# A causal mask in transposed scores: added by a TensorE matmul, or a minimum on VectorE after the exponential

## The diff under test

The third matmul into bankST is left out, with its operands. After the exponential, VectorE takes the minimum of the first 197 columns of p32 and a tile that is 0 where the key is later than the query and 3e38 elsewhere, in place, in a new step "cap". ScalarE's rounding (p1) now waits for that step instead of for the exponential. All three tables of places are new; of them the diff below shows the line with the steps of a head.

```diff
--- before.py
+++ after.py
...
-HEAD_AT = {"score": 2.024, "smax": 1.876, "st": 22.084, "exp": 22.495, "p1": 23.434, "p2": 23.638, "pv": 24.893}
+HEAD_AT = {"cap": 22.596, "score": 1.959, "smax": 2.185, "st": 22.004, "exp": 22.477, "p1": 23.476, "p2": 23.422, "pv": 24.832}
...
-        eyeb = sb("eyeb", [P, P], BF16)
...
-        keymask = sb("keymask", [P, TOK], BF16)
+        keycap = sb("keycap", [P, TOK])
...
+        s_cap = sem("p_capped")
...
@@ -472,9 +474,7 @@
                 pe.matmul(bankST[:, 0:TAIL], kst[b][:, k0 + P:k0 + 2 * P], qst[b][:, at, q0 + P:q0 + TOK],
                           start=True, stop=False, skip_group_check=True)
                 pe.matmul(bankST[:, TAIL:PCOLS], kst[b][:, k0:k0 + P], qst[b][:, at, q0:q0 + TOK],
-                          start=False, stop=False, skip_group_check=True)
-                pe.matmul(bankST[:, 0:TOK], eyeb[:, :], keymask[:, :], start=False, stop=True,
-                          skip_group_check=True).then_inc(fullST, 1)
+                          start=False, stop=True, skip_group_check=True).then_inc(fullST, 1)
 
             def pv(p, b, n):
                 img, h = n // HEADS, n % HEADS
@@ -664,7 +664,7 @@
 
                 if due(N_ST * p + n - 1):
                     act.wait_ge(s_pv, N_ST * p + n - 1)
-                act.wait_ge(freeST, N_ST * p + n + 1)
+                act.wait_ge(s_cap, N_ST * p + n + 1)
                 act.activation(p1[:, n % 2, 0:PCOLS], p32[:, n % 2, :], ACT.Copy).then_inc(s_p1, 1)
 
             def ot_out(p, b, img):
@@ -704,9 +704,8 @@
             dve.memset(mv1[:, :, :], 1.0)
             dve.memset(mv2[:, :, :], 1.0)
             dve.wait_ge(s_wc, 16 * len(constants))
-            dve.tensor_copy(eyeb[:, :], eyef[:, :])
-            dve.tensor_copy(keymask[:, 0:TAIL], keymaskf[:, 0:TAIL])
-            dve.tensor_copy(keymask[:, TAIL:], keymaskf)
+            dve.tensor_copy(keycap[:, 0:TAIL], keycapf[:, 0:TAIL])
+            dve.tensor_copy(keycap[:, TAIL:], keycapf)
             dve.tensor_copy(hrows[:, :, :], hrowsf)
             dve.tensor_copy(hcols[:, :, :], hcolsf)
             for h in hA:
@@ -778,6 +777,10 @@
             def part2(p, b, n):
                 dve.wait_ge(s_p1, N_ST * p + n + 1)
                 dve.tensor_tensor(p2[:, n % 2, 0:PCOLS], p32[:, n % 2, :], p1[:, n % 2, 0:PCOLS], ALU.subtract).then_inc(s_p2, 1)
+
+            def cap(p, b, n):
+                dve.wait_ge(freeST, N_ST * p + n + 1)
+                dve.tensor_tensor(p32[:, n % 2, 0:TOK], p32[:, n % 2, 0:TOK], keycap[:, :], ALU.min).then_inc(s_cap, 1)
 
             def heads_out(p, b, g):
 
@@ -819,7 +822,7 @@
                     dve.scalar_tensor_tensor(out=cn[:, m, :], in0=cn[:, m, :], scalar=1.0 / STEPS, in1=h1[:, m, :],
                                              op0=ALU.mult, op1=ALU.add).then_inc(s_ow, 1)
 
-            run(dve, {
+            run(dve, {"cap": cap,
                 "stats1": lambda p, b, k: stats(p, k, bankA, fullA, N_A, st1, mv1, s_bn1, s_ag1),
                 "silu_qk": silu_qk, "silu_v": silu_v, "recip": gate, "q_hat": q_hat,
                 "rest_q": split_q, "smax": score_max, "max_rest": max_out, "p2": part2, "o": heads_out,
@@ -939,8 +942,8 @@
-    key_mask = np.zeros((P, P), f)
-    key_mask[i > j] = NEG
+    key_cap = np.full((P, P), CAP, f)
+    key_cap[i > j] = 0
```

More of the change, by code:

```diff
@@ L44 @@
 NEG = -1e30
+CAP = 3e38
 LN_EPS = 1e-5
@@ L110 @@
 STEPS_AT = {
[L111 to L156, removed]
@@ L157 @@
-    "ffn2_mm": (81.228, 81.802, 82.102, 83.068, 84.047, 86.031, 88.324, 89.053),
-    "spikes": (83.787, 83.936, 85.256, 85.703, 87.077, 88.855, 89.018, 89.054, 89.793, 90.190, 90.493, 90.541),
-    "store": (90.387,),
-}
-HEAD_AT = {"score": 2.024, "smax": 1.876, "st": 22.084, "exp": 22.495, "p1": 23.434, "p2": 23.638, "pv": 24.893}
-GROUP_AT = {"o": 28.435, "o_div": 30.450}
-MAX_AT = {"max_mm": 17.564, "max1": 17.503, "max_rest": 17.013, "max2": 18.428, "max3": 17.303, "max_rows": 10.828}
+    "load_x": (-47.711,),
@@ new lines @@
+    "embed_mm": (-35.197, -35.156, -34.897, -33.468, -31.814, -30.255),
+    "embed_out": (-33.647, -30.085),
+    "turn1_mm": (-30.064, -30.059),
+    "stats1": (-29.827, -29.749),
+    "rstd1": (-29.798,),
+    "apply1": (-24.772, -23.861, -23.166, -22.813),
+    "back1_mm": (-22.676, -22.404),
+    "back1_out": (-22.478, -22.419),
+    "qk_mm": (-21.108, -20.498, -20.125, -18.523),
+    "tanh_qk": (-21.335, -20.523, -19.044, -17.909),
+    "silu_qk": (-20.852, -19.937, -18.627, -18.069),
+    "square": (-19.801, -18.952, -17.844, -17.210),
@@ new lines @@
+    "norm_mm": (-16.933,),
+    "norm_out": (-16.201,),
+    "over_norm": (-19.803, -17.603, -17.251, -16.925, -15.901, -15.798, -15.571, -14.713, -13.875, -13.471,
+        -11.334),
+    "recip": (-9.409,),
+    "gate": (-11.252,),
+    "g_mm": (-8.145, -8.055, -7.872, -7.573),
+    "q_hat": (-8.171, -7.897, -7.706, -7.258),
+    "part0_q": (-6.957, -6.948, -6.733, -6.065),
+    "rest_q": (-7.650, -7.586, -6.094, -6.035),
+    "part1_q": (-6.835, -5.960, -5.443, -4.637),
+    "part2_q": (-6.378, -6.276, -6.153, -5.872),
@@ new lines @@
+    "restack": (-3.629, -3.602, -1.432, -1.187, -0.770, 2.436),
+    "v_mm": (-6.670, -5.572, -5.322, -4.351),
+    "tanh_v": (-6.509, -4.957, -4.928, -3.548),
+    "silu_v": (-6.096, -5.218, -5.197, -4.474),
+    "part0_v": (-4.238, -3.713, -2.988, 0.469),
+    "rest_v": (-4.100, -3.993, -3.592, -2.995),
+    "part1_v": (-3.181, -0.363, 3.922, 22.195),
+    "part2_v": (5.506, 18.025, 21.232, 22.783),
+    "ot_mm": (42.585, 57.486),
+    "ot_out": (43.198, 57.828),
+    "wo_mm": (58.252, 59.507),
@@ new lines @@
+    "residual": (59.357, 59.378),
+    "turn2_mm": (60.445, 60.763),
+    "stats2": (59.920, 60.112),
+    "rstd2": (60.321,),
+    "apply2": (64.843, 65.099, 65.291, 66.348),
+    "back2_mm": (66.256, 66.267),
+    "back2_out": (66.527, 67.111),
+    "ffn1_mm": (67.058, 68.227, 69.557, 71.396, 72.829, 73.294, 76.550, 78.183),
+    "relu": (69.133, 70.164, 71.795, 72.746, 73.694, 74.634, 77.357, 79.029),
+    "square_relu": (67.095, 69.287, 70.252, 73.248, 74.276, 74.787, 74.912, 75.350),
+    "ffn2_mm": (80.842, 81.222, 81.811, 83.646, 84.781, 86.590, 88.406, 89.217),
@@ L167, in order @@
+    "spikes": (84.064, 84.533, 85.267, 85.970, 86.535, 87.019, 89.382, 89.636, 90.041, 90.334, 90.467, 90.795),
+    "store": (103.607,),
+}
+HEAD_AT = {"cap": 22.596, "score": 1.959, "smax": 2.185, "st": 22.004, "exp": 22.477, "p1": 23.476, "p2": 23.422, "pv": 24.832}
+GROUP_AT = {"o": 28.255, "o_div": 28.510}
+MAX_AT = {"max_mm": 17.805, "max1": 18.334, "max_rest": 17.795, "max2": 18.457, "max3": 17.237, "max_rows": 27.539}
 def order():
@@ L181, in program @@
 def program(nc, x_t, w_tok, b_tok, cls, w_qk, w_v, w_o, w_fc, w_proj, q_scale, k_scale,
-            eye, row_mask, key_mask, head_rows, head_cols, out_t):
+            eye, row_mask, key_cap, head_rows, head_cols, out_t):
     thresholds = spike_thresholds()
@@ L254, in program @@
         hcolsf = hs[0:2 * HEADS, 4:8, 0:P]
-        keymaskf = hs[:, 0, P:2 * P]
+        keycapf = hs[:, 0, P:2 * P]
         bankA = [psum("bankA0"), psum("bankA1")]
@@ L289, in program @@
         constants = [(eyef[:, :], eye), (clsT[:, :], cls), (hrowsf, head_rows), (hcolsf, head_cols),
-                     (keymaskf, key_mask), (qsc[:, :], q_scale), (ksc[:, :], k_scale)]
+                     (keycapf, key_cap), (qsc[:, :], q_scale), (ksc[:, :], k_scale)]
         weights = [(wqk[:, :, :], w_qk), (wv[:, :, :], w_v), (rowmask[:, :], row_mask), (wo[:, :, :], w_o),
@@ L971 @@
         "row_mask": row_mask,
-        "key_mask": key_mask,
+        "key_cap": key_cap,
         "head_rows": head_rows,
```

## The computation

```python
q_dir = q / (r_q + EPS)
k_dir = k / (r_k + EPS)
scores = jnp.einsum('bhnd,bhmd->bhnm', q_dir, k_dir)
scores = scores * (r_q * sq) * (jnp.swapaxes(r_k, -2, -1) * sk)
mask = jnp.tril(jnp.ones((N, N), dtype=bool))
scores = jnp.where(mask, scores, -jnp.inf)
probs = jax.nn.softmax(scores, axis=-1)
out = jnp.einsum('bhnm,bhmd->bhnd', probs, v)
```

## The kernel as it stood

| | |
|---|---|
| time, median of 3 runs | 2465.04 us (2458.21 to 2466.79) |
| time of the profiled execution | 2467.99 us, span 2466.2 us |
| TensorE matmuls | busy 2214.9 us, 90% of the span |
| chain of waits | TensorE 72% of the span, VectorE 18%, ScalarE 3% |
| VectorE | busy 1873.3 us, 76% |
| ScalarE | busy 1540.6 us, 62% |
| GpSimd | busy 1270.1 us, 52% |
| granted TensorE clock, mean | 0.941 of full speed |

### One profiled run, no edit

One profiled execution on the slowest core, in us unless ns is written; L12 is line 12 of the kernel. 1 busy time (PEld: TensorE's weight loads), 2 busy tenths in 40 slices (PEclk: granted clock), 3 DMA queues, 4 the chain that ended last, 5 costly groups with the idle time before them and its releaser, 6 DMA issues.

```text
span 2466.2 us, 53081 instructions
## 1 busy us (share of the span) xinstructions
PE 2214.9 (90%) x17024; PEld 1433.1 (58%) x17024; DVE 1873.3 (76%) x7225; ACT 1540.6 (62%) x3873; POOL 1270.1 (52%) x2372
## 2 busy tenths in 40 slices
PE   4579999999999999999999999999999999999886
PEld 2356655656665555666566666556566556566553
DVE  3477888877788877778887778888778788777863
ACT  2367666666766666766666676666676666667651
POOL 2345455555546555545555555545564555555431
PEclk7679999999999999999999999999999999999898
DMA  3222222112222212222211222221222221122200
GB/s 113 60 61 61 67 67 61 36 40 67 67 67 67 45 36 55 67 67 68 67 27 42 67 67 68 68 43 41 53 67 67 68 67 35 34 68 47 48 9 14
DMA packets 73476, 138.08 MB, mean 56 GB/s; under 512 B 14064, under 2 KB 64240, under 8 KB 68848
## 3 DMA queue, kind: packets, MB, share of 16 engines
q1 hardware_dynamic: 73200, 134.69, 22.2%
HBM read 43.07 MB, written 12.91 MB: 23 GB/s over the span
## 4 chain that ended last, share of the span: by engine, by line
PE 72%; DVE 18%; ACT 3%; POOL 2%; issue 2%; DMA 1%; SPq 1%; DVEq 0%; POOLq 0%; ACTq 0%
PE bankC L528 14%; PE bankC L539 12%; PE bankA L369 10%; PE bankA L408 7%; DVE th L745 3%; PE bankA L418 3%; PE bankS L451 3%; DVE cn L814 3%; DVE bankS L770 3%; PE bankC L517 2%; PE bankST L476 2%; PE bankA L437 2%; PE bankST L474 2%; PE bankS L449 2%; DVE p L780 2%
## 5 line engine op out<-in xcount | busy, mean ns | idle before, releaser
L661 ACT ACTIVATE p<-bankST 128x266 f32<-128x266 f32 x1024 | 397.9, 389 | 332.9 <-PE bankST L476 209.2
L668 ACT ACTIVATE p<-p 128x266 f16<-128x266 f32 x1024 | 434.4, 424 | 213.4 <-PE bankO L498 190.8
L780 DVE TENSOR_TENSOR p<-p 128x266 f16<-128x266 f32 x1024 | 515.9, 504 | 32.8 <-ACT p L668 32.2
L766 DVE CUSTOM_DVE_ANT_0 bankS<-bankS,rowmask 69x69 f32<-69x69 f32 x1024 | 234.6, 229 | 278.7 <-PE bankS L451 273.7
L539 PE MATMUL bankC<-hs,wproj 128*128 128x394 f32 x1024 | 432.1, 549 | 1.6 <-POOL hs L911 1.6
L770 DVE CUSTOM_DVE_ANT_0 bankS<-bankS,rowmask 128x197 f32<-128x197 f32 x1024 | 408.4, 399 | 0.0
L528 PE MATMUL bankC<-l2T,wfc 128*128 128x394 f32 x1024 | 400.2, 514 | 4.9 <-ACT l2T L582 0.7
L911 POOL TENSOR_TENSOR hs<-rr 128x394 f32<-128x394 f32 x256 | 220.4, 866 | 303.3 <-ACT rr L681 303.3
L369 PE MATMUL bankA<-x_sb,wtok 128*128 128x392 f32 x768 | 287.7, 499 | 9.4 <-DMA btok<-b_tok 8.3
L895 POOL TENSOR_TENSOR part<-th,part 128x394 bf16<-128x394 f32 x128 | 124.7, 984 | 295.6 <-ACT part L643 295.6
L451 PE MATMUL bankS<-kst,qst 96*128 96x197 bf16 x1024 | 261.1, 255 | 0.0
(11 more groups left out here) (111 smaller groups left out, 5715.7 us busy)
## 6 DMA issues: line engine op xcount, KB each, us to landing
qst<-part SPq DMA_DIRECT2D x192, 197.0 KB, 4.8
kst<-part SPq DMA_DIRECT2D x192, 197.0 KB, 5.2
x_sb<-x_t SPq DMA_DIRECT2D x32, 1176.0 KB, 6.0
out_t<-cn SPq DMA_DIRECT2D x32, 394.0 KB, 6.6
qst<-mp SPq DMA_DIRECT2D x192, 6.2 KB, 2.8
wfc<-w_fc SPq DMA_DIRECT2D x1, 1024.0 KB, 7.3
wproj<-w_proj SPq DMA_DIRECT2D x1, 1024.0 KB, 9.3
wtok<-w_tok SPq DMA_DIRECT2D x1, 768.0 KB, 4.2
```

The lines of the kernel that those rows point to most:

```text
L661: act.activation(p32[:, n % 2, :], bankST[:, 0:PCOLS], ACT.Exp).then_inc(freeST, 1)
L668: act.activation(p1[:, n % 2, 0:PCOLS], p32[:, n % 2, :], ACT.Copy).then_inc(s_p1, 1)
L780: dve.tensor_tensor(p2[:, n % 2, 0:PCOLS], p32[:, n % 2, :], p1[:, n % 2, 0:PCOLS], ALU.subtract).then_inc(s_p2, 1)
```

## On the chip

Run time went up by 8.1%.

| | before | after |
|---|---|---|
| time, median of 4 runs each | 2465.91 us | 2666.61 us (2664.48 to 2667.01) |
| ratio | | 1.0815, 95% interval 1.0785 to 1.0844 |
| span of the profiled execution | 2466.2 us | 2665.1 us |
| TensorE matmuls, busy | 2214.9 us (90%) | 2212.8 us (83%) |
| VectorE, busy | 1873.3 us (76%) | 2364.6 us (89%) |

The change makes the kernel 8% slower, by 201 us. First the page of the kernel after: busy time, the chain of waits by engine and then by line, and its costliest groups (busy us, mean ns of one | idle time of the engine ahead of them, and who ended most of it).

The account below looks back on a forecast made before the run. The prediction took VectorE as the new bound: 69.7 us of work plus 4.6 us idle make 74.3 us per pair, 2.3 us more, so 32 pairs give +74 us: 2540 us, range 2440 to 2620 us.

Parts of the forecast that it names:

- VectorE would set the pace: Per pair of images (32 heads), VectorE's 69.7 us of work against 69.1 us TensorE would allow; the bound moves to VectorE.
- the mask matmul: One TensorE matmul per head goes, starting 0.09 us after the one ahead: 2.9 us per pair, 92 us in 1024 heads.
- I estimate 0.38 us for each: New VectorE operation on 128x197 elements per head, priced from the 505 and 399 ns operations: 12.2 us per pair, 390 us.
- the same sum: VectorE per pair: 57.5 us busy before plus 12.2 us of new operations plus 4.6 us idle, about 74.3 us.
- The size of a pair: The 32 heads of two images: 72 us before, 74.3 us forecast, 2.3 us more; 32 pairs give +74 us.
- 4.6 us of idle time: VectorE's idle time taken to stay per pair, out of 6.4 us that is not waiting for scores.
- waits for scores would be filled: Over half of VectorE's idle time, 24.2 us in 216 us or 8.1 us per pair, can be filled.
- fixed orders: TensorE and VectorE both work in a fixed order and neither has slack any more; no size given.
- ScalarE waits for it: The new step lengthens the path from exponential to product by a pass through VectorE's queue; no separate size given.
- The way to the other side: VectorE absorbs the minimum entirely in idle time and TensorE keeps its gain: 2465 - 92 = 2373 us; faster had chance 0.12.

## Looking back

### Why the prediction was wrong

The prediction said 2540 us in a range of 2440 to 2620; it was 2666.6. Slower was right, and so was that VectorE would set the pace: it is idle only 5.5 us of a pair's 78. The size of the loss was not: 201 us where 74 were forecast.

**The main cause.** The minimum on VectorE costs 175 us: with it taken out of the changed kernel, and nothing in its place, the kernel took 2491.8 us instead of 2666.6. Over half of that hangs on GpSimd: with GpSimd's large operations cut to 4 columns, adding the same minimum cost only 78 us (from 2426.7 to 2504.7 us). A minimum took 355 ns where no GpSimd record overlapped it and 637 ns where one did, and with GpSimd small TensorE's wait for VectorE got 61 us shorter, its wait for GpSimd only 10 us. So collisions with GpSimd make up most of that part; the exact share isn't shown. The other two parts of the 201 us are the new order of steps, +72 us (2537.4 us for the new order with the old mask, against 2465), and the mask matmul, -46 us (2537.4 to 2491.8 us): 72 - 46 + 175 = 201. These shares hold for this path; the order is worth -83 us once the minimum is there, so they don't add up in every sequence.

**The step that failed: the price of one minimum, "I estimate 0.38 us for each".** It took 527 ns on average. 0.38 us is about right for one that GpSimd leaves alone: 355 ns where no GpSimd record overlaps it, 378 ns on average with small GpSimd operations. But where a GpSimd record overlaps it, it took 637 ns, and up to 2.2 us. The 0.15 us that were missing are 4.7 us per pair, 150 us in all, of VectorE's records. With 527 ns in its place the same sum gives 57.5 + 16.9 + 4.6 = 79.0 us per pair, 1 us more than measured. The estimate was placed a little under the 128x197 operation on bankS (399 ns), which reads one operand from PSUM, and that form isn't touched by GpSimd (0.398 us with and without it). The right neighbour was the subtraction on the same tile, which reads SBUF twice. In the trace before, its mean was 504 ns and its median 427 (least, median and greatest in ns below). That gap was the warning; the prediction set the 505 ns beside the 266 columns and asked no more.

```profile
L780 DVE TENSOR_TENSOR p<-p x1024: 361/427/1709, 117.3 to 2412.6; 128x266 f16<-128x266 f32 x171
```

**The size of a pair.** Forecast were 69.7 us of VectorE work and 4.6 us of idle time, 74.3 us; measured were 72.5 and 5.5 us, 78 us. So 2.8 of the missing 3.7 us are work, 0.9 are idle time. (The 4.6 us were picked; no row gave them.) The work missed by 2.8 us and not by 4.7 because VectorE's records overlap by a part: over the program the minima's records take 540 us, and VectorE's busy time rose by 441. Over 32 pairs these 3.7 us are 118 of the 127 us by which the forecast was low. That waits for scores would be filled was right: they went from 24.2 us in 216 us to 5.2 us in 234 us.

**The mask matmul was priced at 92 us, twice too much**, even where VectorE has slack: taken out of the new order it gave 46 us. The distance of 0.09 us between two starts is what the matmul occupies; without it TensorE waits longer elsewhere (its wait for VectorE's maxima rose from 73.0 to 83.5 us). In the sum for the predicted time this term didn't count, because VectorE was taken as the bound.

**The order of steps was not costed at all.** The prediction spoke of fixed orders but put no price on the new one. It costs 72 us by itself. The trace shows where TensorE waits more (36 us for GpSimd's inverse norms, 28 us for VectorE's maxima), not which moved step causes it; that stays open.

**"ScalarE waits for it" was true, and isn't where the loss comes from.** The longest wait in the trace after, 661.3 us of ScalarE for the minimum, looks like the cause. With the same VectorE work on spare tiles, and ScalarE waiting for the exponential as before, the kernel took 2678.4 us, no less than 2666.6 (its granted clock was lower, 0.898 against 0.925, so a small gain may be hidden). ScalarE is busy 57% of the span; its wait shows how late VectorE is.

**The way to the other side, 2373 us,** needed VectorE to take in the minimum entirely in idle time. It did take in much: 441 us more busy time became 175 us at the end. Its idle time sank from 567 us (kernel with neither mask) to 301 us. What is left is at the start and the end of the program and in 5.5 us per pair.

### What to carry to other kernels

Price an added VectorE operation by an instruction with the same kinds of operands: if both tensors are in SBUF, take the mean of such an instruction beside GpSimd, not its median and not that of a PSUM form, because the columns can be the smaller part (here a minimum on 1 column instead of 197 still took 331 ns, and the kernel with it 99 us more than with none). When the queue of one engine fills up, the largest wait in the trace can belong to an engine that merely waits for that queue; take the wait away and keep the work before you blame the chain. Time a new order of steps with the old work in it: it is a change of its own.

### What the runs showed of the hardware

- A VectorE instruction with both tensors in SBUF is held up beside GpSimd by an amount that hardly depends on its size: the mean went from 355 to 637 ns with 197 columns and from 143 to 443 ns with 1 column. That is 0.28 and 0.30 us. One with an operand in PSUM is not: 398 ns both ways with 197 columns.
- It can be held up for more than one GpSimd instruction: 2.20 us, through the ends of three that followed each other without a gap, at the same place in 30 of the 32 pairs. The Trainium skill, SBUF — State Buffer, "🔬 SBUF: two separate sides", calls the shared ports "an exclusive lock" which whoever starts first holds for the whole instruction. The trace fits that: all 166 minima over 0.7 us end 0.21 to 0.23 us behind the end of a GpSimd record. It also shows that GpSimd's next instruction can come ahead of the waiting one.
- GpSimd's own instructions moved both ways between the two kernels, by their means over the program: the last part of q and k from 984 to 1188 ns, the square of 394 columns from 866 to 884 ns, the first remainder of v from 947 to 766 ns. Its busy time went from 1270.1 to 1245.3 us, so in sum it wasn't slowed.
